# Score matmuls in the two halves of the PE rows, alternating between the two passes

### What does this kernel compute?

```python
xn = _layernorm(x)
q = (xn @ Wq.T + bq) * 8 ** -0.5           # 16 heads of 8
k = xn @ Wk.T                              # one head of 8
v = xn @ Wv.T + bv
scores = jnp.einsum('bthd,bsd->bhts', q, k)
probs = jax.nn.softmax(scores, axis=-1)
ctx = jnp.einsum('bhts,bsd->bthd', probs, v)
x = x + ctx @ Wo.T + bo + ffn(xn)
```

### What does the change do?

Six of the nine products are kept (high x high, high x middle, middle x high, middle x middle, high x low, low x high), so a stack has 48 rows. Pass A's stacks lie on partitions 64 to 111; pass B's lie on 0 to 47, with the three maximum rows on 48 to 50. The matmuls take just these rows as operands. In the loop a B matmul is followed at once by an A matmul, bank by bank: B0 A0 B1 A1, `pv` of the step before, B2 A2 B3 A3. Scratch tensors for q and k are split into a near and a far one (four products and two), so a stack is loaded by four transfers in place of two, and the zeroing of the stacks on GpSimd goes.

```diff
-ROWS = 9 * HD
+PROWS = 6 * HD
+UP = 64
...
             def load_a(i, par):
                 u = 2 * i + par
-                moves = stacks(qa, ka, i, par)
+                moves = stacks(qa, ka, UP, i, par)
...
-            for stack in (kb, ka, qa, qb):
-                nc.gpsimd.memset(stack[:].bitcast(F32), 0.0).then_inc(stack_zeros, 1)
...
-            def a_step(a, pos, loads):
+            def a_half(a, pos, loads, half):
 
                 par, s = divmod(pos, A_STEPS)
                 tt, h = divmod(s, HPG)
-                if s == 0:
-                    pe.wait_ge(a_in[par], A_LOADS * (loads + 1))
-                wait(pe, max_taken, a - 1)
+                rows = slice(UP, UP + PROWS)
+                if half == 0:
+                    if s == 0:
+                        pe.wait_ge(a_in[par], A_LOADS * (loads + 1))
+                    wait(pe, max_taken, a - 1)
+                mm = nc.tensor.matmul(ps[:, 2 * (pos % 2) + half, :], qa[rows, par, h, tt * P:(tt + 1) * P],
+                                      ka[rows, par, half * CH:(half + 1) * CH], start=True, stop=True)
+                if half == 1:
+                    mm.then_inc(a_scores, 1)
+
+            def a_step(a, pos, loads):
                 for half in range(2):
...
+                    a_half(a, pos, loads, half)
...
             def main(i):
                 for g in range(2 * GROUPS):
-                    b_pair(i, g, 0)
                     deep = is_last_pair(i) and g > A_OVER
+                    x = START_A + 2 * g
+                    a = 2 * A_STEPS * i + x
+                    more = not (isinstance(a, int) and a >= UNITS * A_STEPS)
+                    for k in range(2):
+                        b_score(i, g, k)
+                        if more:
+                            a_half(a, x % (2 * A_STEPS), i + 1, k)
                     if deep:
-                        b_pair(i, g, 1)
+                        b_score(i, g, 2)
+                        b_score(i, g, 3)
                     if g > 0:
                         pv(i, g - 1)
                     elif not (isinstance(i, int) and i == 0):
                         pv(i - 1, 2 * GROUPS - 1)
-                    if not deep:
-                        b_pair(i, g, 1)
                     if g == TURN_MAX:
                         turn_max(i, 1)
                     if g == GROUPS + TURN_MAX and not is_last_pair(i):
                         turn_max(i + 1, 0)
+                    for k in range(2):
+                        if not deep:
+                            b_score(i, g, 2 + k)
+                        if more:
+                            a_half(a + 1, (x + 1) % (2 * A_STEPS), i + 1, k)
```

More of the change, by code:

```diff
@@ L75, in sem @@
             return ctx.enter_context(nc.semaphore(name))
-        q_scr = nc.dram_tensor("q_scr", [HD, 3, UNITS, HPG, CH], BF16, kind="Internal").ap()
-        k_scr = nc.dram_tensor("k_scr", [B, HG, HD, 3, 3 * T], BF16, kind="Internal").ap()
+        q_near = nc.dram_tensor("q_near", [HD, 2, UNITS, HPG, CH], BF16, kind="Internal").ap()
+        q_far = nc.dram_tensor("q_far", [HD, 2, UNITS, HPG, CH], BF16, kind="Internal").ap()
+        k_near = nc.dram_tensor("k_near", [PAIRS, HD, 2, 2 * T], BF16, kind="Internal").ap()
+        k_far = nc.dram_tensor("k_far", [PAIRS, HD, 2 * T], BF16, kind="Internal").ap()
         c_scr = nc.dram_tensor("c_scr", [PAIRS, 2, P, CH], F32, kind="Internal").ap()
@@ L82, in build @@
         n_scr = nc.dram_tensor("n_scr", [PAIRS, P // HG, T], F32, kind="Internal").ap()
-        q_rd = q_scr.rearrange("d m u h t -> (d m) u (h t)")
-        k_rd = k_scr.rearrange("b g d m (n t) -> (b g) (d m n) t", n=3)
+        qn_rd = q_near.rearrange("d m u h t -> (d m) u (h t)")
+        qf_rd = q_far.rearrange("d m u h t -> (d m) u (h t)")
+        kn_rd = k_near.rearrange("i d m (n t) -> i (d m n) t", n=2)
+        kf_rd = k_far.rearrange("i d (n t) -> i (d n) t", n=2)
         c_rd = c_scr.rearrange("i u (g r) t -> i u g r t", r=32)
@@ L180, in build @@
         small_loaded = sem("small_loaded")
-        stack_zeros = sem("stack_zeros")
         kb_ones = sem("kb_ones")
@@ L326, in split_q @@
                 for g in range(HG):
-                    wait(eng, q_stored[s][g], 48 * (c // 2))
+                    wait(eng, q_stored[s][g], 64 * (c // 2))
             wait(eng, q_step, 4 * c + step)
@@ L346, in store_k @@
             def store_k(b, g, stored):
-                src = k_parts[32 * b:32 * b + HD, :, :].rearrange("p n t -> p (n t)").unsqueeze(1)
-                sp.dma_start(k_scr[b, g, :, :, :], src.broadcast_to([HD, 3, 3 * T])).then_inc(stored, 16)
+                rows = k_parts[32 * b:32 * b + HD, :, :]
+                near = rows[:, 1:3, :].rearrange("p n t -> p (n t)").unsqueeze(1).broadcast_to([HD, 2, 2 * T])
+                sp.dma_start(k_near[HG * b + g, :, :, :], near).then_inc(stored, 16)
+                sp.dma_start(k_far[HG * b + g, :, :], rows[:, 0:2, :].rearrange("p n t -> p (n t)")).then_inc(stored, 16)
             def store_q(c, g):
@@ L355, in store_q, with stacks @@
                 sp.wait_ge(q_step, 4 * c + 4)
-                for m in range(3):
-                    dst = q_scr[:, m, 2 * (HG * b + g) + tc, :, :].rearrange("d h t -> h d t")
+                u = 2 * (HG * b + g) + tc
+                for scr, j, m in ((q_near, 0, 0), (q_near, 1, 1), (q_far, 0, 0), (q_far, 1, 2)):
+                    dst = scr[:, j, u, :, :].rearrange("d h t -> h d t")
                     sp.dma_start(dst, q_parts[rows, tc, m, :]).then_inc(q_stored[tc][g], 16)
[L360 to L365, removed]
+            def stacks(q_dst, k_dst, low, i, par):
+                qn = qn_rd[:, ds(2 * i + par, 1), :].broadcast_to([2 * HD, 2, HPG * CH])
+                qf = qf_rd[:, ds(2 * i + par, 1), :].squeeze(1)
+                kn = kn_rd[ds(i, 1)].squeeze(0)
+                kf = kf_rd[ds(i, 1)].squeeze(0)
+                address(sp, qn, qf, kn, kf)
+                near, far = slice(low, low + 4 * HD), slice(low + 4 * HD, low + PROWS)
+                return [(q_dst[near, par, :, :].rearrange("p h t -> p (h t)"), qn),
+                        (q_dst[far, par, :, :].rearrange("p h t -> p (h t)"), qf),
+                        (k_dst[near, par, :], kn), (k_dst[far, par, :], kf)]
             def load_a(i, par):
                 u = 2 * i + par
-                moves = stacks(qa, ka, i, par)
+                moves = stacks(qa, ka, UP, i, par)
                 wait(sp, a_scores, A_STEPS * (u - 1))
@@ L375, in load_b @@
                 u = 2 * i + par
-                moves = stacks(qb, kb, i, par)
+                moves = stacks(qb, kb, 0, i, par)
                 moves.append((v_st[:, par, :, :, :].rearrange("p k s c -> p (k s c)"),
@@ L387, in load_m @@
                 for p in range(MROWS):
-                    sp.dma_start(qb[ROWS + p:ROWS + p + 1, par, :, :],
+                    sp.dma_start(qb[PROWS + p:PROWS + p + 1, par, :, :],
                                  nm_parts[:, par, p, :]).then_inc(m_in[par], 16)
@@ L432, in _ @@
             sp.wait_ge(consts_ready, 2)
-            sp.wait_ge(stack_zeros, 4)
             for par in range(2):
-                sp.dma_start(kb[ROWS:ROWS + MROWS, par, :], ones_row[:, :]).then_inc(kb_ones, 16)
+                sp.dma_start(kb[PROWS:PROWS + MROWS, par, :], ones_row[:, :]).then_inc(kb_ones, 16)
             sp.wait_ge(k_done, 1)
@@ L439, in _ @@
             store_q(0, 0)
-            sp.wait_ge(k_stored[0], 16)
+            sp.wait_ge(k_stored[0], 32)
             sp.wait_ge(kb_ones, 32)
-            sp.wait_ge(q_stored[0][0], 48)
+            sp.wait_ge(q_stored[0][0], 64)
             load_a(0, 0)
             store_q(1, 0)
-            sp.wait_ge(q_stored[1][0], 48)
+            sp.wait_ge(q_stored[1][0], 64)
             load_a(0, 1)
@@ L459, in _ @@
             load_m(0, 0)
-            sp.wait_ge(k_stored[1], 16 * (B * HG - 1))
+            sp.wait_ge(k_stored[1], 32 * (B * HG - 1))
             for tc in range(2):
                 for g in range(HG):
-                    sp.wait_ge(q_stored[tc][g], 48 * B)
+                    sp.wait_ge(q_stored[tc][g], 64 * B)
             load_a(1, 0)
@@ L812, in _ @@
             dve.wait_ge(kvT_ready, 2)
-            nc.vector.tensor_copy(k_parts[:, 0, :], kvT[:, :]).then_inc(k_split, 1)
+            nc.vector.tensor_copy(k_parts[:, 1, :], kvT[:, :]).then_inc(k_split, 1)
             dve.wait_ge(k_split, 1)
-            nc.vector.tensor_tensor(k_rest[:, :], kvT[:, :], k_parts[:, 0, :], ALU.subtract).then_inc(k_split, 1)
+            nc.vector.tensor_tensor(k_rest[:, :], kvT[:, :], k_parts[:, 1, :], ALU.subtract).then_inc(k_split, 1)
             dve.wait_ge(k_split, 2)
-            nc.vector.tensor_copy(k_parts[:, 1, :], k_rest[:, :]).then_inc(k_split, 1)
+            nc.vector.tensor_copy(k_parts[:, 2, :], k_rest[:, :]).then_inc(k_split, 1)
             dve.wait_ge(k_split, 3)
```

(31 more changed lines are left out.)

### What did one profiled run look like?

The page is one execution under the profiler, slowest core; times in us unless marked ns, Lnnn a source line. Parts: engine busy times, 40 slices in busy tenths (PEclk is TensorE's granted clock), DMA queues, the critical chain, the costliest instruction groups (busy, mean ns, idle before and its releaser), DMA issues.

```text
span 1072.6 us, 15781 instructions
## 1 busy us (share of the span) xinstructions
PE 945.6 (88%) x4908; PEld 352.6 (33%) x4993; DVE 820.4 (76%) x929; ACT 699.1 (65%) x1251; POOL 207.1 (19%) x159
## 2 busy tenths in 40 slices
PE   1898989999998998999899999989999896476494
PEld 1455533332322322232233223323223222254254
DVE  6655768888887887888788778868888506898976
ACT  1644457777776776777777677767777897253360
POOL 8176800000000000000000000000000004573844
PEclk9999999999999999999999999989999999596887
DMA  5052121112211121131112113111201201010000
GB/s 143 17 137 58 35 76 29 48 46 56 75 38 50 34 62 39 50 94 37 50 30 67 39 49 83 51 50 29 78 1 49 75 8 51 10 30 10 10 20 30
DMA packets 33543, 52.19 MB, mean 49 GB/s; under 512 B 7638, under 2 KB 21478, under 8 KB 31180
## 3 DMA queue, kind: packets, MB, share of 16 engines
q1 hardware_dynamic: 30220, 49.83, 17.3%
q10 hardware_dynamic: 2784, 1.58, 0.6%
q0 software_dynamic: 480, 0.14, 0.1%
HBM read 33.96 MB, written 12.98 MB: 44 GB/s over the span
## 4 chain that ended last, share of the span: by engine, by line
PE 71%; DVE 14%; ACT 6%; issue 5%; DMA 2%; SPq 1%; POOL 0%; ACTq 0%; DVEq 0%
PE ps L1142 22%; PE ps L1155 22%; PE ps L1111 19%; DVE arena L946 4%; ACT probs L728 4%; PE ps L1022 4%; PE ps L1039 2%; DVE qa L930 1%; DVE arena L956 1%; PE ps L1002 1%; DMA xres<-_attn_hidden_states_dram 1%; DVE arena L938 1%; DVE xres L917 1%; SPq L358 1%; PE ps L1232 1%
## 5 line engine op out<-in xcount | busy, mean ns | idle before, releaser
L840 DVE TENSOR_REDUCE negmax<-ps 128x1 f32<-128x1024 f32 x512 | 606.5, 1219 | 166.6 <-PE ps L1111 164.6
L728 ACT ACTIVATE probs<-ps 128x512 f32<-128x512 f32 x1024 | 553.2, 597 | 182.0 <-PE ps L1142 170.2
L1142 PE MATMUL ps<-qb,kb 128*128 128x512 bf16 x976 | 309.1, 386 | 22.9 <-ACT probs L728 17.7
L1155 PE MATMUL ps<-probs,v_st 128*32 128x512 f32 x2048 | 274.2, 608 | 2.6 <-ACT probs L728 0.6
L1111 PE MATMUL ps<-ka,qa 128*128 128x512 bf16 x987 | 263.1, 382 | 4.7 <-DVE negmax L840 2.8
L1142 PEld LDWEIGHTS ps<-qb,kb 128*128 128x128 bf16 x1024 | 81.4, 97 | 356.2 <-ACT probs L728 321.4
L604 POOL TENSOR_TENSOR xnT<-xnT 64x1024 f32<-64x1024 f32 x8 | 19.8, 2469 | 695.6 <-DMA xnT<-r_scr 695.6
L1111 PEld LDWEIGHTS ps<-ka,qa 128*128 128x128 bf16 x1024 | 99.5, 98 | 126.1 <-issue 15.5
L1022 PE MATMUL ps<-xnT,wT 128*128 128x512 f32 x192 | 94.5, 620 | 17.6 <-ACT arena L659 15.4
L584 POOL TENSOR_TENSOR arena<-arena 128x512 f32<-128x512 f32 x48 | 70.1, 1468 | 134.1 <-ACT arena L661 133.9
L1155 PEld LDWEIGHTS ps<-probs,v_st 128*32 128x32 f32 x2048 | 40.4, 108 | 62.9 <-issue 61.0
(11 more groups left out here) (115 smaller groups left out, 494.3 us busy)
## 6 DMA issues: line engine op xcount, KB each, us to landing
qa<-q_scr SPq DMA_DIRECT2D x16, 576.0 KB
qb<-q_scr SPq DMA_DIRECT2D x16, 576.0 KB
v_st<-arena SPq DMA_DIRECT2D x16, 256.0 KB
c_scr<-ctx_raw SPq DMA_DIRECT2D x16, 256.0 KB, 2.1
q_scr<-arena SPq DMA_DIRECT2D x48, 64.0 KB
ka<-k_scr SPq DMA_DIRECT2D x16, 144.0 KB
kb<-k_scr SPq DMA_DIRECT2D x16, 144.0 KB
xres<-_attn_hidden_states_dram SPq DMA_DIRECT2D x8, 256.0 KB, 6.7
```

Of the source, the lines that this page charges most:

```text
L728: nc.scalar.activation(probs[:, g % 2, k, :], ps[:, b_bank(i, g, k), :], ACT.Exp).then_inc(exp_done, 1)
L840: nc.vector.tensor_reduce(negmax[:, par, h, tt:tt + 1], ps[:, slot:slot + 2, :], AX.XY, ALU.max, negate=True).then_inc(max_taken, 1)
L1142: nc.tensor.matmul(ps[:, b_bank(i, g, k), :], kb[:, par, kt * P:(kt + 1) * P], qb[:, par, 4 * slot + 2 * k2 + j, :], start=True, stop=True ...
L1155: last = nc.tensor.matmul(ps[32 * q:32 * q + 32, 6 + par, :], v_st[:, par, kt, slot, :], probs[:, g % 2, q, :], start=(u_g == 0), stop=(u_ ...
```

### How fast was the old version?

| | |
|---|---|
| profiled execution, span | 1072.6 us |
| measured time, median of three | 1077.12 us |
| PE busy | 945.6 us (88%) |
| VectorE busy | 820.4 us (76%) |
| ScalarE busy | 699.1 us (65%) |
| exponentials (L728), 1024 of them | 553.2 us, 597 ns each |
| maxima (L840), 512 | 606.5 us, 1219 ns each |
| B score matmuls (L1142) | 309.1 us busy |
| `pv` matmuls (L1155) | 274.2 us busy |
| A score matmuls (L1111) | 263.1 us busy |
| granted TensorE clock, 300 to 700 us | 1.00 |

### What happened to the run time?

Slower: a run takes 2.4% more time than it did.

The changed kernel took 1101.09 us in the median of four runs (1100.51 to 1102.71), the kernel before 1077.33 us in the same comparison. The ratio is 1.024, with a 95% interval of 1.021 to 1.027: slower by 2.4%. The profiled execution has a span of 1098.5 us against 1072.6 us. The mean granted clock was 0.922 to 0.927 in all four runs of the changed kernel; in twenty later runs of the kernel before it was 0.954 to 0.963.

A forecast was written before the change was run, and what follows sets the result against it. A ScalarE-TensorE ring of 2.89 us per step was taken to bound the kernel. A1's +24 us, less roughly 7 us for shorter fills, with transfers and start at zero, was taken as +19 us: 1096 us, range 1060 to 1128 us.

The forecast's parts named there:

- a delay that did not occur: Loop step, A1 between B1 and `pv`: A1 trails B1 by its weight load, 0.10 us in 236 steps, +24 us.
- shorter fills: B1 and B2 in the loop: filling only half the array could give back roughly 236 x 0.03 = 7 us.
- a ring that pass A is not in: Loop step: ScalarE and TensorE waits through B1, `pv`, B2 and two exponentials take 2.89 us; halving score time removes almost nothing.
- The other case that was priced: Loop step, between B1 and `pv`: halves run one after the other, A1 costs about 0.22 us in 236 steps, +52 us.
- The start of the changed kernel: Before the loop: the start was put at zero change, as were the transfers.

### Why was the prediction right in time and wrong in its reason?

The prediction gave 1096 us with a range of 1060 to 1128 us, slower; measured were 1101.09 us. The direction and the size held, the mechanism did not: that the number came out within 5 us is luck. The forecast was +24 us for a delay that did not occur, less 7 us for shorter fills, and with the delay at nothing the same sum gives 1070 us, faster. The 24 us that were measured come in the main from the granted clock, which had no term.

**The step is set by a ring that pass A is not in: right.** The prediction said that a ring of waits between ScalarE and TensorE closes the loop step: the last exponential of a step lets B1 start, then come `pv`, B2, and two exponentials, 2.89 us in all. Two B and two A matmuls saved on TensorE should therefore save nothing. They saved nothing: with the halves working at once, a step at full clock measures 2.88 us in the median, as before (so the shorter fill, priced at 0.03 us per step, did not show either), and TensorE only idles more (82% busy from 320 to 860 us in place of 96%).

**A1 costs 0.10 us in each of 236 steps: wrong.** The new order puts the A matmul A1 between B1 and `pv`, and the prediction let it hold up `pv` by one weight load. This was the term that carried the forecast. In the changed kernel A1 starts 0.01 us after B1, and `pv` comes no later than before. The Trainium skill, "TensorEngine Tiling (Array Packing)", section "Key Properties", says that different tiles can load weights and multiply in parallel; the trace agrees to 0.01 us. The other case that was priced, one after the other at 0.22 us and +52 us, is what the new order does on full 128-row operands: 1122.8 us, +47 us, with 0.22 us more from B1 to `pv`. So the ring was sized rightly and the overlap too timidly.

**The granted clock was not in the sum at all: the omission that decided the time.** The main cause of the 24 us is that TensorE's clock falls to 1.2 GHz for 10 to 14 us at each of the five turns of the hardware loop, and at a few other places, where the kernel before kept 2.4 GHz at four of the five turns. The time at half clock in the attention part rises from 13.7 to 81.9 us. A step takes 4.20 us there in place of 2.88, so by an estimate at this rate (0.31 us lost per microsecond) the extra 68.3 us cost 21.5 of the 25.9 us between the two spans, 17 of them behind the five turns. Two things show the cause. With the loop written out, so that nothing is turned, the clock holds from 157 to 826 us and the changed kernel takes 1070.8 us; some 15 of the 30 us that this gives are the pauses themselves, and the half clock that went (81.9 to 41.0 us) makes 13 more at the same rate. And a pass of the loop with its turn got longer by 3.7 us (95.3 to 98.9), all of which the time at half clock accounts for.

**Why the clock falls now.** At each turn ScalarE stalls twice, for some 3 us in total, and TensorE with it, in both kernels, and the pause is no longer than before: TensorE's longest single idling at a turn is 1.74 us before and 1.77 us after. The kernel before comes through four of five on 2.4 GHz. A low busy share alone does not let the clock fall, since without turns it held at 81% busy. The change lowers the work of the array around the pause in two ways, by less busy time and by fewer rows, and the runs show an effect of each. Busy time: repeated A matmuls that bring TensorE from 82 to 95.5% busy, with rows and order as they are, shorten the falls at the turns from 61.4 to 34.1 us in sum (1095.1 us). Rows: these falls still come at every turn, and at 97.5% busy too, while the same new order on 128-row operands, 96.4% busy, has none. The old order put back on the half-row operands gives 1091.3 us, with a fall at every turn. With both passes in one half and the old order, TensorE is 99.7% busy with at most 51 rows of scores and stays at 1.2 GHz almost throughout: 1676.5 us. The Trainium skill, "TensorE: Matmul & The Clock Gate", section "What's actually happening", says that the clock is set by how busy the PE has been recently. This last run differs from a reading of that sentence as busy time alone: with the same matmuls in the same order on 128 rows the clock was 0.99, on at most 51 rows of one half it was 0.50.

**What stays open.** The two contributions were not separated into shares: the run with the old order changes both the spacing of the matmuls and their overlap, and its runs scatter from 1082 to 1111 us with the clock. Six products on operands padded with zeros to 128 rows were not run, so whether the loss would go with the padding, and whether the number of rows or their place counts, is not known. The kernel before without loop turns was not run either. An estimate from the rows here: without its five pauses of some 3 us and the one fall behind a turn (6.8 us) it would take about 1058 to 1060 us, so the changed kernel without turns, at 1070.8 us, would still be some 11 us slower; it has 41.0 us at half clock, the kernel before 6.8 us outside the turns. The start of the changed kernel is 2.2 us later at its first exponential, where the prediction had put nothing; in the other runs with the same start it came at 143.4 to 147.3 us (144.8 in the changed kernel), so this may be the scatter of single executions. Some 2.5 us behind the last turn are not explained by the clock either.

### What carries over to other kernels?

Before halving TensorE's work, find the ring of waits that sets the step, and add up its links from the timeline: busy share and overlapping records made TensorE look saturated here (96% busy), and yet the step stayed at 2.88 us when four of its eight score matmuls no longer took a time of their own. Then ask what the granted clock will do: a kernel that rides over short pauses at 2.4 GHz may stop doing so once its matmuls use fewer rows or leave gaps, as here, where each fall then lasted 10 to 14 us and cost 0.31 us per microsecond. If fewer rows are used, compare the row of the granted clock in the two profiles first, and look for the pause (here the turn of a hardware loop) that sets off the fall.

### What did the runs show of the hardware that I had not expected?

- Two matmuls in different halves of the rows run fully at once: starts 0.01 us apart, 0.39 us each, the same 0.39 us as one alone on 128 rows.
- Matmuls on at most 51 rows in one half, with TensorE 99.7% busy, kept the granted clock at 0.50 for 1304 us; with the passes in two halves it was 0.97 from 320 to 860 us in the same order.
- Superfluous matmuls shortened the time at half clock: with two per step, some 470 in all, the mean granted clock of a run was 0.929 to 0.939, without them 0.922 to 0.927. The time went from 1101 to 1095 us, with intervals that overlap.
- The clock fell at loop turns at which TensorE never idled for more than 1.8 us at a time, and held from 157 to 826 us at 81% busy where there was no such pause.
- The turn of the hardware loop costs about 3 us per pass in both kernels, and the stall is ScalarE's. In the changed kernel ScalarE was free at 431.07 us and B0's result out at 431.03, yet its first exponential of the new pass started at 433.05 and the second at 435.30. Written out, the loop had no such pause, and a pass took 92.6 us. What ScalarE stalls for is not shown.
